# Moving a denominator's token count from TensorE to VectorE, and two layer norms' roots from GpSimd

### What does this kernel compute?

```python
x = x + attn(layernorm(x))
x = x + ffn(layernorm(x))      # x / s_in cast to e4m3, product, * (s_in * s_k), + bias
# attn, per head:
num = (q @ kv) * scale + vsum
den = (q @ ksum) * scale + seq_len        # seq_len = 256
o = (num / den + conv5(v) + b) * (h @ Wg.T)
return o @ Wo.T
```

### What does the change do?

`sum_v` loses the two count matmuls. `w_v` gets eight zero columns, and the remaining matmul of each sequence starts the accumulation over all 136 columns. `invert` first adds 256 on VectorE, waits for it, and takes the reciprocal of the result. `ROOT1` and `ROOT2` put the roots of unit 1's first norm and unit 14's second norm on ScalarE and VectorE too (`recip1`, `nmr1_root`, `recip2`, `nmr2_root`). The last unit's x2 is written to `p_num` in PSUM instead of SBUF. The call orders of all engines and of the transfers are changed.

```diff
-ROOT1 = 1
-ROOT2 = LAST
+ROOT1 = 2
+ROOT2 = LAST - 1
...
-        w_v = sb("w_v", [P, D])
+        w_v = sb("w_v", [P, NW])
...
-        ones = sb("ones", [P, P], BF16)
-        twos = sb("twos", [P, TPB * H], BF16)
+        den = sb("den", [P, TPU, H])
...
+        x2_end = p_num[:, :, 0:D]
...
-            sp.dma_start(ident[:], ident_c).then_inc(ident_in, 16)
             load_first_x(0)
             load_first_x(1)
+            sp.dma_start(ident[:], ident_c).then_inc(ident_in, 16)
...
+            nc.gpsimd.memset(w_v[:, D:NW], 0.0)
...
-            pow2(14)
             add_bias(12)
...
-                nc.vector.tensor_tensor(ob[:, LAST % 3, half], x2[:, LAST % 4, half], yc[:, s, half],
+                nc.vector.tensor_tensor(ob[:, LAST % 3, half], x2_end[:, half], yc[:, s, half],
                                         ALU.add).then_inc(end_ob_done[j], 1)
...
-                    last = nc.vector.tensor_scalar(h2[:, LAST % 3, t], x2[:, LAST % 4, t], stats[:, t, 1:2],
+                    last = nc.vector.tensor_scalar(h2[:, LAST % 3, t], x2_end[:, t], stats[:, t, 1:2],
                                                    rs2[:, s, t:t + 1], ALU.subtract, ALU.mult)
...
-                nc.vector.reciprocal(rden[:, part], p_num[:, part, D:NW]).then_inc(rden_done, 1)
+                nc.vector.tensor_scalar(den[:, part], p_num[:, part, D:NW], float(S), None,
+                                        ALU.add).then_inc(den_done, 1)
+                dve.wait_ge(den_done, count_last(u, j=j))
+                nc.vector.reciprocal(rden[:, part], den[:, part]).then_inc(rden_done, 1)
...
-                nc.vector.tensor_tensor(x2[:, u % 4, part], p_proj if j is None else p_end_proj[j],
+                nc.vector.tensor_tensor(x2[:, u % 4] if j is None else x2_end[:, part], p_proj if j is None else p_end_proj[j],
                                         xs[:, u % NX, part], ALU.add).then_inc(x2_done, 1)
...
-                    pair = x2[:, u % 4, TPB * b:TPB * (b + 1)].rearrange("p a d -> p d a")
+                    x2_unit = x2[:, u % 4] if j is None else x2_end
+                    pair = x2_unit[:, TPB * b:TPB * (b + 1)].rearrange("p a d -> p d a")
...
-            recip2(15, 0)
-            stats2(15, 1)
+            stats2(15, 1)
+            recip2(15, 0)
             end_norm2(0)
...
-                    nc.tensor.matmul(p_num[:, TPB * j:TPB * (j + 1), D:NW], ones[:],
-                                     twos[:].rearrange("p (t h) -> p t h", t=TPB), start=True, stop=False)
-                for j in range(BPU):
-                    nc.tensor.matmul(p_num[:, TPB * j:TPB * (j + 1), 0:D],
+                    nc.tensor.matmul(p_num[:, TPB * j:TPB * (j + 1), 0:NW],
                                      hsum[:, u % 3, j:j + 1].to_broadcast([P, P]),
-                                     w_v[:].unsqueeze(1).to_broadcast([P, TPB, D]), start=False, stop=False)
+                                     w_v[:].unsqueeze(1).to_broadcast([P, TPB, NW]), start=True, stop=False)
```

More of the change, by code:

```diff
@@ L377, in _ @@
             store(7)
+            store(8)
+            store(9)
             swap_q(15)
-            store(8)
             turn_h2(12)
+            store(10)
             turn_h2(13)
-            store(9)
-            store(10)
             store(11)
@@ L548, in _ @@
             conv_outer(2)
+            var_eps1(5)
+            norm1(4)
+            norm2(0)
+            move_v(3)
             move_hT(4)
-            norm2(0)
             norm1(5)
-            move_v(3)
+            conv_outer(3)
             act.wait_ge(w_ready, 1)
@@ L555, in _ @@
             quantise_if_small(0, is_small)
-            conv_outer(3)
+            conv_middle(3)
             var_eps2(1)
-            conv_middle(3)
+            move_y(0)
             var_eps1(6)
-            move_y(0)
+            move_hT(5)
+            move_v(4)
             norm2(1)
-            move_v(4)
             norm1(6)
-            move_hT(5)
+            var_eps1(7)
+            conv_middle(4)
+            var_eps2(2)
             quantise_if_small(1, is_small)
-            var_eps1(7)
             conv_outer(4)
-            conv_middle(4)
+            round_identity()
             move_y(1)
-            var_eps2(2)
+            norm2(2)
+            move_v(5)
+            move_hT(6)
+            var_eps1(8)
             norm1(7)
-            move_v(5)
-            norm2(2)
-            move_hT(6)
+            quantise_if_small(2, is_small)
+            var_eps2(3)
             conv_middle(5)
+            move_y(2)
             conv_outer(5)
[L577 to L580, removed]
             norm2(3)
             move_v(6)
+            norm1(8)
             move_hT(7)
+            quantise_if_small(3, is_small)
             conv_middle(6)
-            quantise_if_small(3, is_small)
+            move_y(3)
+            var_eps2(4)
             conv_outer(6)
-            var_eps2(4)
-            move_y(3)
-            norm1(8)
             move_v(7)
@@ L593, in _ @@
             move_hT(8)
+            quantise_if_small(4, is_small)
             conv_middle(7)
-            quantise_if_small(4, is_small)
+            var_eps1(10)
             move_y(4)
+            var_eps2(5)
             conv_outer(7)
-            var_eps2(5)
             norm1(9)
+            norm2(5)
             move_v(8)
-            var_eps1(10)
-            norm2(5)
+            norm1(10)
             move_hT(9)
-            conv_middle(8)
             conv_outer(8)
             quantise_if_small(5, is_small)
+            var_eps1(11)
             var_eps2(6)
             move_y(5)
-            norm1(10)
+            conv_middle(8)
+            norm2(6)
             move_v(9)
-            var_eps1(11)
-            norm2(6)
             move_hT(10)
-            var_eps1(12)
[L615 to L620, removed]
+            norm1(11)
+            quantise_if_small(6, is_small)
+            conv_outer(9)
+            conv_middle(9)
+            var_eps2(7)
+            move_y(6)
+            var_eps1(12)
             norm2(7)
@@ L642, in _ @@
             norm2(9)
+            norm1(14)
             move_v(12)
-            norm1(14)
+            move_hT(14)
             conv_middle(12)
+            quantise_if_small(9, is_small)
+            var_eps2(10)
+            var_eps1(15)
             conv_outer(12)
[L647 to L650, removed]
             move_y(9)
@@ L786, in _ @@
             add_q(1)
-            pow1(4)
-            pow1(5)
[L789 to L794, removed]
+            round_ffn_weights()
+            add_k(2)
+            sum_outer(1)
+            pow2(0)
+            add_q(2)
+            add_k(3)
+            pow1(5)
             sum_outer(2)
             pow2(1)
+            pow1(6)
             add_q(3)
-            pow1(6)
             add_bias(0)
             sum_outer(3)
-            pow1(7)
             add_k(4)
@@ L804, in _ @@
             add_q(4)
+            pow1(7)
             final_sum(0)
             sum_outer(4)
+            add_bias(1)
+            pow1(8)
+            pow2(3)
             add_k(5)
-            add_bias(1)
-            pow2(3)
-            pow1(8)
+            add_bias(2)
             add_q(5)
             final_sum(1)
+            final_sum(2)
             sum_outer(5)
@@ L815, in _ @@
             pow2(4)
+            add_bias(3)
             add_q(6)
-            add_bias(2)
-            add_bias(3)
             pow1(9)
+            sum_outer(6)
             add_k(7)
-            final_sum(2)
-            sum_outer(6)
+            add_q(7)
             pow2(5)
             final_sum(3)
-            add_q(7)
+            pow1(10)
+            add_bias(4)
+            add_q(8)
             sum_outer(7)
-            pow1(10)
             add_k(8)
-            add_q(8)
             pow2(6)
-            add_bias(4)
+            pow1(11)
             final_sum(4)
-            pow1(11)
+            sum_outer(8)
+            add_k(9)
+            add_bias(5)
+            pow2(7)
             add_q(9)
-            add_k(9)
-            sum_outer(8)
-            pow2(7)
             pow1(12)
-            add_bias(5)
+            final_sum(5)
             sum_outer(9)
@@ L865, in _ @@
             add_q(13)
+            pow2(11)
             add_k(14)
[L867 removed]
+            sum_outer(13)
+            final_sum(9)
+            add_bias(10)
             add_q(14)
[L869 to L870 removed]
             pow2(12)
[L872 removed]
+            final_sum(10)
             add_k(15)
+            sum_outer(14)
             add_bias(11)
[L875 to L876 removed]
             pow2(13)
@@ L1193, in _ @@
             add_lepe(2)
+            conv_tap(3, 1)
+            gate(2)
+            conv_tap(3, 2)
             mask_kv(3)
-            gate(2)
-            conv_tap(3, 1)
             stats1(7)
+            turn_k_unit(4)
+            residual(2)
             invert(3)
-            conv_tap(3, 2)
-            residual(2)
+            stats2(2)
```

(187 more changed lines are left out.)

242 lines of the change are left out of this document (115 added, 127 removed).

### What did one profiled run look like?

How to read it: one execution, slowest core, us unless ns; L and a number is a source line. 1 busy time by engine, 2 the same in 40 slices (tenths; PEclk the granted TensorE clock), 3 DMA queues, 4 the chain that set the end, 5 groups by cost and what they waited for, 6 DMA issues and landing times.

```text
span 164.2 us, 3725 instructions
## 1 busy us (share of the span) xinstructions
PE 152.6 (93%) x1079; PEld 125.1 (76%) x1079; DVE 149.8 (91%) x270; ACT 122.4 (75%) x332; POOL 132.9 (81%) x157
## 2 busy tenths in 40 slices
PE   7999999999999899999989999999999999999620
PEld 2487897988879586988969797988888898886400
DVE  0899999989999898999998899999899999999992
ACT  3369875869989487869879998685998577667831
POOL 1086399898788699989999879899999998789970
PEclk9999999999999999999999999999999999999965
DMA  5933222324211407147262414213211703333413
GB/s 145 300 123 80 68 66 52 78 40 116 50 55 32 134 1 188 41 96 190 38 204 55 145 45 133 66 32 89 77 64 36 191 4 96 74 91 125 165 68 128
DMA packets 16391, 15.52 MB, mean 95 GB/s; under 512 B 8944, under 2 KB 10352, under 8 KB 16368
## 3 DMA queue, kind: packets, MB, share of 16 engines
q1 hardware_dynamic: 15936, 14.99, 32.7%
q10 hardware_dynamic: 432, 0.26, 0.5%
HBM read 5.02 MB, written 4.19 MB: 56 GB/s over the span
## 4 chain that ended last, share of the span: by engine, by line
PE 75%; ACT 6%; POOL 5%; DMA 5%; issue 4%; DVE 3%; ACTq 0%; POOLq 0%; DVEq 0%
PE bank L1427 8%; PE bank L1465 8%; PE bank L1438 8%; PE p_num L1487 8%; PE bank L1418 7%; PE p_num L1479 7%; PE bank L1447 7%; PE bank L1506 6%; DMA h2T<-h 5%; PE bank L1455 4%; PE bank L1496 4%; PE bank L1410 4%; PE bank L1394 3%; ACT h L488 2%; PE bank L1548 2%
## 5 line engine op out<-in xcount | busy, mean ns | idle before, releaser
L1078 DVE SCALAR_TENSOR_TENSOR acc<-bank,columns,acc 128x510 f32<-128x510 f32 (+1 forms) x48 | 35.3, 734 | 0.5 <-ACT outer L456 0.3
L426 ACT ACTIVATE h<-xs,nmr,rs 128x128 f32<-128x128 f32 x60 | 24.6, 485 | 2.3 <-POOL nmr L708 2.3
L488 ACT ACTIVATE h<-x,nmr,rs 128x128 bf16<-128x128 f32 x60 | 24.6, 482 | 1.7 <-POOL nmr L719 1.7
L761 POOL TENSOR_TENSOR acc<-acc,outer 128x508 f32<-128x508 f32 x16 | 20.3, 1269 | 5.1 <-DVE acc L1078 5.1
L705 POOL TENSOR_TENSOR rs<-ve,minus_half 128x4 f32<-128x4 f32 x15 | 15.2, 1012 | 9.3 <-ACT ve L417 9.2
L752 POOL TENSOR_TENSOR k<-k_turned 128x512 f32<-128x512 f32 x16 | 20.4, 1273 | 1.9 <-DVE k_turned L1063 1.9
L745 POOL TENSOR_TENSOR qT<-q_turned,q_swapped 128x512 f32<-128x512 f32 x16 | 20.4, 1276 | 0.5 <-DMA q_swapped<-q_turned 0.5
L1063 DVE TENSOR_TENSOR k_turned<-bank,turn_k 128x1024 f32<-128x1024 f32 x16 | 19.5, 1216 | 1.2 <-PE bank L1427 1.0
L1051 DVE TENSOR_TENSOR q_turned<-bank,turn_q 128x1024 f32<-128x1024 f32 x16 | 19.4, 1214 | 0.1
L716 POOL TENSOR_TENSOR rs<-ve,minus_half 128x4 f32<-128x4 f32 x15 | 15.2, 1016 | 4.6 <-ACT ve L479 4.5
L770 POOL TENSOR_TENSOR yc<-yb,ffn_in 128x512 bf16<-128x512 bf16 x15 | 17.3, 1157 | 0.9 <-ACT yb L520 0.9
(11 more groups left out here) (85 smaller groups left out, 339.8 us busy)
## 6 DMA issues: line engine op xcount, KB each, us to landing
q_swapped<-q_turned SPq DMA_DIRECT2D x32, 128.0 KB, 2.3
xs<-in_x_dram SPq DMA_DIRECT2D x15, 256.0 KB, 3.1
out_dram<-ob SPq DMA_DIRECT2D x15, 256.0 KB, 2.4
xs<-in_x_dram SPq DMA_DIRECT2D x2, 128.0 KB, 3.2
turn_q<-in_turn_q_dram SPq DMA_DIRECT2D x1, 256.0 KB, 4.9
out_dram<-ob SPq DMA_DIRECT2D x2, 128.0 KB, 1.7
h2T<-h SPq DMA_TRANSPOSE x14, 2.4
w_qk<-in_w_qk_dram ACTq DMA_DIRECT2D x1, 128.0 KB, 3.4
```

Of the source, the lines that this page charges most:

```text
L426: last = nc.scalar.activation(h[:, s, t], xs[:, u % NX, t], ACT.Identity, scale=rs1[:, s, t:t + 1], bias=nmr1[:, s, t:t + 1])
L488: last = nc.scalar.activation(h2[:, s3, t], x2[:, u % 4, t], ACT.Identity, scale=rs2[:, s, t:t + 1], bias=nmr2[:, s, t:t + 1])
L1078: nc.vector.scalar_tensor_tensor(out=part, in0=p_vT[:, :, lo + off:hi + off], scalar=conv_w[:, k:k + 1], in1=part, op0=ALU.mult, op1=ALU.a ...
```

### How long did it take before?

| | before |
|---|---|
| time, median of three | 164.95 us |
| profiled execution, its time / span | 166.01 / 164.2 us |
| TensorE matmul busy | 152.6 us (93%) |
| VectorE busy | 149.8 us (91%) |
| GpSimd busy | 132.9 us (81%) |
| ScalarE busy | 122.4 us (75%) |
| 40 to 80 us: TensorE / VectorE / GpSimd busy | 39.16 / 38.08 / 34.59 us |
| 80 to 120 us: the same | 39.51 / 38.12 / 36.56 us |
| 156 to 164.2 us: the same | 1.46 / 4.92 / 2.97 us, granted clock 0.57 |

### What did the forecast say?

The prediction took TensorE as the limit from 8 to 148 us, then a chain of short steps of the last two units. 164.95 less 2.7 (tail) and 0.5 (middle), rounded to 161.8 us, range 160.0 to 164.2.

### What happened to the run time?

The kernel now needs 1.3% less time.

The changed kernel takes 163.0 us (162.6 to 163.54, four runs) where the kernel before takes 165.12 us beside it: a ratio of 0.9872, with a 95% interval of 0.9851 to 0.9893. That is faster by 2.1 us, inside the range of the prediction and two thirds of its 3.2 us.

The account below looks back on a forecast made before the run.

Parts of the forecast that it names:

- The hold by GpSimd: Last layer norm on VectorE: GpSimd's sums keep its two pairs waiting (1.89, 2.23 us); from PSUM each takes about 0.7 us.
- 2.7 us off, all on the path: Tail: the last norm's two pairs shorten by 2.7 us in all, and the end comes earlier by all of it.
- after 148 us no engine has enough work: Tail: after 148 us a chain of short steps of the last two units sets the end.
- 0.5 us gained in the middle: Steady part: TensorE's saving of 1.4 us and VectorE's added 3.2 us nearly meet; 0.5 us gained, by new orders too.
- The price per unit on TensorE: Steady part: `sum_v` without the two count matmuls costs 0.91 us, 0.09 us less per unit, 1.4 us in all.
- The case that the prediction set against itself: VectorE becomes the limit, its waits stay; middle gains 4 us, tail gives back 2.7: 166.2 us. Chance of slower: 0.09.
- the removal of this power: Tail: with unit 14's power off GpSimd, its last sum ends about a microsecond earlier, so its store shouldn't become the end.
- The start stays with TensorE's 13 warming matmuls: Start of the kernel: still set by TensorE's 13 warming matmuls, with no gain counted there.

### Why the time came out near the prediction, and the split did not

The change made the kernel 2.1 us faster (163.0 against 165.12 us; ratio 0.9872, interval 0.9851 to 0.9893). The forecast was 161.8 us in a range of 160.0 to 164.2, made of 2.7 us from the tail and 0.5 us from the middle. The direction and the range held. The split did not: in the two traces the tail, from the start of the last transposition of v to the end, is 20.3 us in both, and the middle, from the first projection of k to that transposition, is shorter by 2.5 us (136.1 to 133.6). A tail 2.7 us worse and a middle 2.0 us better than forecast nearly cancelled, so that the total came near is in part luck.

**The main cause.** Two things carry the gain: a middle 2.5 us shorter, and a last norm that PSUM freed; new holds in the tail took part of it back.

- The last unit's x2 in PSUM is the one part that was seen to pay without the others (the roots were not run alone). Put alone into the kernel before it gave 163.96 us (ratio 0.9913, interval 0.9886 to 0.994); taken out of the changed kernel it left 164.5 us, so it is worth 1.5 of the 2.1 us there.
- The shorter middle is the other. It came from the count on VectorE together with the orders made for it: with the new orders the middle took 135.2 us with the count on TensorE and 133.6 with it on VectorE. TensorE was busy 1.4 us less in it and idle 1.0 us less. The idle time before was for the most part two waits, 0.54 and 0.48 us, behind DMA transpositions of h2 (the second norm's output) that took 4.54 and 3.25 us; after, none took over 3.1 us. More than half of the middle's gain was given back in the tail, which with x2 in SBUF is 21.7 us in the changed kernel, 1.4 longer than before. The root step of unit 14, new on VectorE, is the larger part of that: with it freed the tail fell by 0.9 us, from 20.3 to 19.4.

**The hold by GpSimd: right in mechanism and size.** The prediction said that the two pairs of the last norm (1.89 and 2.23 us) were kept waiting by GpSimd's sums and would take about 0.7 us each from PSUM. They took 0.73 each, beside the same sums, and 1.44 and 2.36 us again when x2 alone was put back into SBUF. The row that it took for the free length, 340 ns, writes f32 where the pairs write bf16, but the size held. The Trainium skill, "SBUF — State Buffer", section "Who interferes with whom", states that a VectorE operation in a two-port mode, or one with two SBUF inputs against a GpSimd operation that reads SBUF, contends with GpSimd for a shared port pair, and that whichever comes second waits. The traces agree: 1.07 us for a 128x4 operation with both inputs in SBUF, 0.10 us inside the same GpSimd sum with one input in PSUM. Not every operation from SBUF was held: the reciprocal between the pairs took 0.15 us beside GpSimd in the kernel before.

**"2.7 us off, all on the path": wrong.** The 2.7 us did come off the pairs, but the tail gained nothing net. The hold passed to other operations on the chain with inputs in SBUF. The step that multiplies unit 14's mean by its root, new on VectorE, took 1.07 us inside GpSimd's sum. The bias addition of the last unit's first half, now earlier, took 1.13 us, where it took 0.29 when it came after GpSimd's work. The prediction held that after 148 us no engine has enough work; but VectorE was busy for 7.59 of the 8 us from 148 to 156 in the kernel before, and in the changed kernel the chain that ended last runs mostly on VectorE from 147 us on. The first hold was shown by experiment: with one input of unit 14's root step copied to PSUM the kernel took 162.33 us, 0.7 us less than the changed kernel, although one reciprocal was added. The second is read from the traces of kernels with x2 in either place; freeing it wasn't tried. By the changed kernel's trace it is worth up to 0.7 us, an estimate: ScalarE was done with the second half at 156.68 us, and VectorE reached that half's bias addition at 157.37. The step missed because only the operations of before were looked at for the hold, not those that the change added or moved.

**"0.5 us gained in the middle": too small.** The price per unit on TensorE was right: 0.09 us forecast, 0.08 measured (`sum_v` 1.00 to 0.92), 1.3 us over 16 units. So was VectorE's: about 0.2 us forecast, 183 ns measured. Wrong was the belief that the two would nearly cancel. With the new orders TensorE is busy for the whole 80 us between 40 and 120, with VectorE idle for 0.56 us of them (3.80 before). In the old orders the count was no gain: put alone into the kernel before it made it slower, 166.26 us (ratio 1.0055, interval 1.0032 to 1.0079), its middle 0.8 us longer. The case that the prediction set against itself, that VectorE becomes the limit, isn't shown by that: TensorE's longest wait there, 1.48 us, was behind a DMA transposition of h2 that took 4.03 us, and VectorE idled 2.18 us in the same 40 us.

**The orders are no gain by themselves.** Without the roots, the count and the PSUM place they took 166.97 us, slower than before (ratio 1.0092, interval 1.0064 to 1.012). They place unit 14's second norm ahead of unit 13's quantisation, and with the power on GpSimd that norm waited 2.32 us. The prediction had counted the removal of this power only as room on GpSimd.

**A gain hidden by a loss.** The changed kernel with the count put back on TensorE took 163.41 us, within noise of 163.0. Taken alone that says that the count is worth nothing. By stages its middle is 1.6 us longer and its tail 1.1 us shorter, of which 0.9 us is unit 14's root step: there it began together with GpSimd's sum (both at 148.94 us) and took 0.14 us instead of 1.07. Two tenths of a microsecond in the start decided about one.

**"The start stays with TensorE's 13 warming matmuls": right.** These are matmuls on zeros ahead of the first work. In all eight traces the first transposition began 0.16 to 0.21 us before their modelled end, and the first projection of k 0.9 to 1.1 us later. First the kernel before, then the changed kernel:

```profile
1.18 5.73 PE L1394 MATMUL bank<-zero 128*128 128x512 bf16 x13 [1.18 <-DVE zero L898]
6.70 0.75 PE L1410 MATMUL bank<-ident,h 128*128 128x128 f32 x4
...
1.18 4.92 PE L1400 MATMUL bank<-zero 128*128 128x512 bf16 x13 [1.18 <-DVE zero L896]
5.94 0.60 PE L1416 MATMUL bank<-ident,h 128*128 128x128 f32 x4
```

The new order of loads brought x earlier: its first statistics began at 3.1 to 3.3 us in five traces, against 4.1 to 4.4 in the three with the old order. But TensorE gained little by it: x held the first transposition only in the kernel before, by 0.15 us (0.75 in place of 0.60). The head is 0.9 us shorter in the changed kernel's trace mainly because the same 13 matmuls took 4.92 us in place of 5.73. In the five traces with one order of loads they took 4.59 to 5.66 us, so this is no gain of the change. Why their length differs isn't shown.

What stays open: how the middle's gain divides between single moves in the orders, which were run only as a whole; why some DMA transpositions of h2 came late in the other kernels; and what the two roots give by themselves.

### What carries over to other kernels?

Before counting a saving in a tail, list every VectorE operation with its inputs in SBUF that will stand beside GpSimd's work after the change, not only the one that is slow before it; an input in PSUM freed both kinds tried here. A part whose removal changes nothing may still be paying: split the trace at marks common to both kernels and look for a gain and a loss that cancel. What an operation moved between two nearly full engines is worth depends on the orders around it: the same count cost 1.1 us of the whole time in the old orders and shortened the middle by 1.6 us in the new ones, where the whole time changed by no more than the noise. Where the limiting engine waits, follow the wait to its start: here it led to a late DMA transposition and not to the other full engine.

### What was unexpected of the hardware?

A VectorE operation of four columns took 1.07 us because of its operands' place, against 0.10 us with one of them in PSUM, and 0.14 us from SBUF when it began together with GpSimd's sum. Reading the norm's input from PSUM costs little by itself: 405 ns an operation, against 339 ns for a like one (f32 out, not bf16) from SBUF with GpSimd idle. The same 13 matmuls on zeros at the start took 4.59 to 5.73 us in eight traces, and the first work waited for their end. The slowest DMA transposition of h2 took 3.8 to 4.5 us in five kernels and 3.0 to 3.1 in the three with the new orders and the count on VectorE; medians were 2.4 to 2.5 in all.
